# A fused transformer layer stack: constants set at the start, parts of q and k spread one by one, a second matmul beside each of row 0's maxima

### What is the reference?

```python
x = x + attn_a(layernorm(x))     # chosen tokens take the row mirrored along the sequence
x = x + ffn(layernorm(x))        # argmax over 8 centroids; layernorm, 128 -> 512 relu -> 128 per expert
x = x + attn_b(layernorm(x))     # 16 heads of 8
x = x + ffn(layernorm(x))
# attn_b:
q, k, v = split(x @ w_qkv.T)
q, k = rope(q), rope(k)          # x * cos + rot * sin
scores = einsum("blhd,bmhd->bhlm", q, k) / sqrt(8)
out = einsum("bhlm,bmhd->blhd", softmax(scores), v) @ w_out.T
```

### What does the change do?

- The constants of val, q_t[0], k_t[0] and the padding rows are set by VectorE in setup, ahead of its wait for x; q_t[1], q_t[2], k_t[1] and k_t[2] become DMA copies of the first buffers, issued by ScalarE in blocks 2 to 5 of the first experts. GpSimd sets none of them any more, and one `pads` tile serves both routings.
- `kept` holds the parts apart, and `spread` writes and reads each part as soon as it is made.
- Row 0's five projections go to five banks, and VectorE rotates row 0's k from the banks themselves.
- The maxima's three parts go into q_t with two DMAs, not six.
- Beside each of row 0's 64 maxima matmuls stands a second one of the same shape, into a bank that nothing reads.

```diff
-    kept = [[dram(f"kept{n}{k}", (P, 3, L), BF16) for k in range(2)] for n in range(2)]
+    kept = [[dram(f"kept{n}{k}", (3, DH, H, L), BF16) for k in range(2)] for n in range(2)]
...
+                        for k in range(3):
+                            dve.memset(val[k][:], 0.0).then_inc(val_set, 1)
+                        dve.memset(q_t[0][:].bitcast(F32), 0.0).then_inc(rows_set, 1)
+                        dve.memset(k_t[0][:].bitcast(F32), TWO_ONES).then_inc(rows_set, 1)
+                        dve.wait_ge(val_set, 3)
+                        for k in range(3):
+                            by_head = val[k][:, 0:TPB * H * NV].rearrange("p (j h d) -> p j h d", j=TPB, d=NV)
+                            dve.memset(by_head[:, :, :, DH:DH + 1], 1.0).then_inc(val_set, 1)
+                        dve.memset(pads[:, :, 0:2 * D], 0.0).then_inc(rows_set, 1)
...
-            if i < 5:
-                k = (i + 1) // 2
-                if i % 2:
-                    pool.memset(q_t[k][:], 0.0).then_inc(rows_set, 1)
-                else:
-                    pool.memset(k_t[k][:].bitcast(F32), TWO_ONES).then_inc(rows_set, 1)
...
+                            if n == 0 and isinstance(i, int) and 1 < i < RING:
+                                of, k = ((q_t, 1), (q_t, 2), (k_t, 1), (k_t, 2))[i - 2]
+                                act.dma_start(of[k][:], of[0][:]).then_inc(rows_out, 16)
                         over_blocks(act, RING, relu, 0)
+                        if n == 0:
+                            act.wait_ge(rows_out, 64)
...
-                    e.wait_ge(proj_ready, PROJ * b + 2 * k + 2)
-                    o.mark(e.tensor_tensor(by_cos[k][:], raw_t[k][0][:], turn_t[0][:], ALU.mult))
-                    o.run(e.tensor_tensor(by_sin[k][:], raw_t[k][1][:], turn_t[1][:], ALU.mult))
+                    raw = raw_t[k]
+                    if b == 0 and k == 1:
+                        raw = p_s
+                        e.wait_ge(proj_done, 3)
+                    else:
+                        e.wait_ge(proj_ready, PROJ * b + 2 * k + 2)
+                    o.mark(e.tensor_tensor(by_cos[k][:], raw[0][:], turn_t[0][:], ALU.mult))
+                    if b == 0 and k == 1:
+                        e.wait_ge(proj_done, 4)
+                    o.run(e.tensor_tensor(by_sin[k][:], raw[1][:], turn_t[1][:], ALU.mult))
                     o.run(e.tensor_tensor(rest[k][:], by_cos[k][:], by_sin[k][:], ALU.add))
-                    need(e, parts_out[k], 16 * b)
+                    need(e, parts_out[k], 16 * PARTS * b)
                     o.run(e.tensor_copy(parts[k][:, 0, :], rest[k][:]))
+                    e.sem_inc(parts_ready[k], 1)
...
-                    hold(queue, parts_ready[k], b + 1, passed)
                     hold(queue, s_done, GH * STEPS * (b - 2), passed)
...
-                    queue.dma_start(kept[b % 2][k], parts[k][:]).then_inc(parts_out[k], 16)
-                    hold(queue, parts_out[k], 16 * (b + 1), passed)
-                    kept_rows = kept[b % 2][k].rearrange("(a g d) s t -> a s d g t", a=2, d=DH)
-                    for a in range(2):
+                    for part in range(PARTS):
+                        hold(queue, parts_ready[k], PARTS * b + part + 1, passed)
+                        by_row = kept[b % 2][k][part]
+                        queue.dma_start(by_row.rearrange("d g t -> g d t"), parts[k][:, part, :]).then_inc(parts_out[k], 16)
+                        hold(queue, parts_out[k], 16 * (PARTS * b + part + 1), passed)
                         for n in range(6):
-                            at = a * SLOT + n * DH
-                            queue.dma_start(to[at:at + DH, :, :], kept_rows[a, order[n]]).then_inc(rows_in[k], 16)
+                            if order[n] == part:
+                                for a in range(2):
+                                    at = a * SLOT + n * DH
+                                    queue.dma_start(to[at:at + DH, :, :], by_row[:, a * PAIRS:(a + 1) * PAIRS, :])\
+                                        .then_inc(rows_in[k], 16)
...
-                            for k in range(PARTS):
-                                for a in range(2):
-                                    row = a * SLOT + MROW + k
-                                    sp.dma_start(q_t[b % 3][row:row + 1, 4 * part:4 * part + 4, :],
-                                                 neg_t[part][8 * k + 4 * a:8 * k + 4 * a + 4, :]).then_inc(neg_in[part], 16)
+                            for a in range(2):
+                                row = a * SLOT + MROW
+                                sp.dma_start(q_t[b % 3][row:row + PARTS, 4 * part:4 * part + 4, :],
+                                             neg_t[part][4 * PARTS * a:4 * PARTS * (a + 1), :]).then_inc(neg_in[part], 16)
...
+                        def keep_warm(b, j):
+
+                            rows = slice(j % 2 * SLOT, j % 2 * SLOT + MROW)
+                            pe.matmul(p_s[j % 2][:], k_t[b % 3][rows, j, 0:P], q_t[b % 3][rows, j, :], start=True, stop=True)
...
+                            p_proj = p_b
+                            if b == 0:
+                                p_proj = (p_b, p_a, p_s[0], p_s[1], p_o)[i]
+                                reader["b"] = (proj_ready, PROJ)
+                            else:
+                                shared("b", (proj_ready, PROJ * b + i + 1))
...
                                         maxima(b + 1, TPB * s + j)
                                     if valid(c):
                                         scores(b, par, s, j)
+                                    if c == -1:
+                                        keep_warm(b + 1, j)
```

More of the change, by code:

```diff
@@ L191, in build @@
         passed = sem("passed")
-        val_set, rows_set = sem("val_set"), sem("rows_set")
+        val_set, rows_set, rows_out = sem("val_set"), sem("rows_set"), sem("rows_out")
         def setup():
@@ L434, in make_tables @@
             return dve.tensor_copy(block_r[:], blk_s[:, 2, :])
-        def fill_pads(pool, pads, ready):
-            pool.memset(pads[:, :, 0:2 * D], 0.0).then_inc(ready, 1)
-            pool.iota(pads[:, :, 2 * D].bitcast(I32), [[P, pads.shape[1]]], base=T, channel_multiplier=1).then_inc(ready, 1)
         def send_pads(queue, part, rows, pads, pads_known, pads_out):
@@ L472, in route @@
                 tables = table_memory(0, own)
-                pads = sb("pads", [P, E + DUMP, ROW], to=own)
                 p_t = [ps(f"p_t0_{k}", [P, L], to=own) for k in range(2)]
@@ L499, in _ @@
                     def _(sp):
-                        sp.wait_ge(pad_ready, 3)
+                        sp.wait_ge(pad_ready, 2)
                         for each in sorted_rows:
@@ L587, in _ @@
                             chunk(r)
-                        act.wait_ge(pad_ready, 3)
+                        act.wait_ge(pad_ready, 2)
                         send_pads(act, 1, rows, pads, pads_known, pads_out)
@@ L663, in _ @@
                             .then_inc(pad_ready, 1)
-                        fill_pads(pool, pads, pad_ready)
+                        pool.iota(pads[:, :, 2 * D].bitcast(I32), [[P, pads.shape[1]]], base=T, channel_multiplier=1)\
+                            .then_inc(pad_ready, 1)
                         hold(pool, w_in, 48, passed)
@@ L670, in _ @@
                                 .then_inc(wide_ready, 1)
-                        hold(pool, pad_ready, 3, passed)
+                        hold(pool, pad_ready, 2, passed)
                         for i in range(NT):
@@ L847, in send @@
                                                     res[:, k % RING, :], None).then_inc(out_sent[k % RING], 16)
[L848 to L855, removed]
+                        over_blocks(pool, 0, send, 0)
                         for k in range(RING):
@@ L900, in attention @@
                 tables = table_memory(1, own)
-                pads = sb("pads1", [P, E, ROW], to=own)
                 neg = sb("neg", [P, TPB, H], to=own)
                 neg_r = sb("neg_r", [P, TPB, 2, 4], to=own)
-                neg_p = sb("neg_p", [P, TPB, PARTS, 2, 4], BF16, to=own)
+                neg_p = sb("neg_p", [P, TPB, 2, PARTS, 4], BF16, to=own)
                 neg_t = [sb(f"neg_t{k}", [PARTS * 8, L], BF16, to=own) for k in range(2)]
@@ L938, in attention @@
                 tables_step, pads_known = sem("tables_step"), sem("x3_pads_known")
-                pad_ready, pads_out = sem("x3_pad_ready"), sem("x3_pads_out")
+                pads_out = sem("x3_pads_out")
                 taken_set, norm_step_done, h_ready, xn_ready = sem("taken_set"), sem("norm_step_done"), sem("x3_h_ready"), sem("x3_xn_ready")
@@ L1021, in _ @@
                         over_rows(sp, -3, row)
-                        sp.wait_ge(pad_ready, 2)
                         send_pads(sp, 0, rows, pads, pads_known, pads_out)
@@ L1069, in row @@
                         def row(b, par, half, valid, c):
```

(50 more changed lines are left out.)

### What did one profiled run look like?

The page is one execution under the profiler, slowest core; times in us unless marked ns, Lnnn a source line. Parts: engine busy times, 40 slices in busy tenths (PEclk is TensorE's granted clock), DMA queues, the critical chain, the costliest instruction groups (busy, mean ns, idle before and its releaser), DMA issues. The chain is left out here.

```text
span 1479.7 us, 32861 instructions
## 1 busy us (share of the span) xinstructions
PE 1203.0 (81%) x8239; PEld 623.9 (42%) x8240; DVE 1123.5 (76%) x3348; ACT 897.8 (61%) x2012; POOL 662.6 (45%) x772
## 2 busy tenths in 40 slices
PE   5246379994379989989989989999999988839998
PEld 4135369992012223323323323323322322229998
DVE  6898476663388898898899889889889887136665
ACT  3257335561007777777777777777777777705555
POOL 3127775554144234535635635534544521154555
PEclk7555589996559999999999999999999999958999
DMA  8022423330332233133123123223323210023332
GB/s 243 0 84 103 132 74 100 103 101 26 71 65 58 40 64 80 43 53 90 56 53 87 57 65 69 67 58 66 72 54 66 67 44 7 18 73 99 102 103 81
DMA packets 92186, 107.04 MB, mean 72 GB/s; under 512 B 12523, under 2 KB 77348, under 8 KB 92068
## 3 DMA queue, kind: packets, MB, share of 16 engines
q1 hardware_dynamic: 77984, 76.79, 22.3%
q0 software_dynamic: 10752, 26.30, 5.3%
q10 hardware_dynamic: 3332, 2.56, 0.7%
HBM read 61.74 MB, written 43.07 MB: 71 GB/s over the span
## 5 line engine op out<-in xcount | busy, mean ns | idle before, releaser
L1123 DVE TENSOR_REDUCE neg<-p_max 128x1 f32<-128x512 f32 x1024 | 679.2, 682 | 123.4 <-PE p_max L1344 122.4
L1259 ACT ACTIVATE prob<-p_s 128x512 f32<-128x512 f32 x1024 | 563.0, 599 | 239.7 <-PE p_s L1316 232.1
L1344 PE MATMUL p_max<-k_t,q_t 48*128 48x512 bf16 x1024 | 336.4, 397 | 62.0 <-DVE neg L1123 36.4
L1316 PE MATMUL p_s<-q_t,k_t 64*128 64x512 bf16 x1024 | 334.2, 385 | 28.7 <-ACT prob L1259 27.4
L1330 PE MATMUL p_o<-prob,val 128*32 128x512 f32 x2048 | 273.4, 605 | 10.5 <-ACT o_t L1265 9.5
L837 ACT ACTIVATE hid<-p_hid,pack 128x128 f32<-128x128 f32 x576 | 164.2, 368 | 171.5 <-PE p_hid L797 171.5
L1344 PEld LDWEIGHTS p_max<-k_t,q_t 48*128 48x128 bf16 x1024 | 71.8, 94 | 387.5 <-DVE neg L1123 337.5
L797 PE MATMUL p_hid<-xn_t,w_blk 128*128 128x128 f32 x1152 | 157.1, 281 | 4.6 <-DVE w_blk L752 2.5
L806 PE MATMUL p_res<-w_sb,hid 128*128 x1152 | 156.3, 279 | 1.4 <-DVE res L764 1.1
L752 DVE COPY w_blk<-w_sb 128x512 f32 x144 | 74.7, 519 | 103.2 <-PE p_hid L797 78.9
L797 PEld LDWEIGHTS p_hid<-xn_t,w_blk 128*128 128x128 f32 x1152 | 144.4, 197 | 5.6 <-DVE w_blk L752 3.2
(11 more groups left out here) (225 smaller groups left out, 1548.0 us busy)
## 6 DMA issues: line engine op xcount, KB each, us to landing
x_blk<-sorted SPq DMA_DIRECT2D x144, 128.5 KB, 2.0
q_t<-kept SPq DMA_DIRECT2D x192, 64.0 KB
kept<-parts SPq DMA_DIRECT2D x31, 384.0 KB, 2.7
k_t<-kept SPq DMA_DIRECT2D x180, 64.0 KB
xb<-x SPq DMA_DIRECT2D x16, 256.0 KB, 3.8
xr<-x SPq DMA_DIRECT2D x16, 256.0 KB, 3.2
q_t<-neg_t SPq DMA_DIRECT2D x192, 4.0 KB
sorted<-pads SPq DMA_DIRECT2D x2, 1028.0 KB, 7.1
```

What stands on the lines that cost most here:

```text
L1123: dve.tensor_reduce(neg[:, j, 2 * g + a:2 * g + a + 1], max_bank(n)[:], AX.X, ALU.max, negate=True)\
L1259: act.activation(prob[s % 2][:, k, :], p_s[k % 2][:], ACT.Exp, scale=SCALE)\
L1316: pe.matmul(p_s[k % 2][:], k_t[b % 3][rows, h // 2, t * P:(t + 1) * P], q_t[b % 3][rows, h // 2, :], start=True, stop=True).then_inc(s_don ...
L1344: pe.matmul(max_bank(n)[:], q_t[b % 3][rows, g, j * P:(j + 1) * P], k_t[b % 3][rows, g, :], start=True, stop=True).then_inc(max_done, 1)
```

### What were the times without the change?

| | |
|---|---|
| median of 3 runs | 1481.59 us (1480.83 to 1483.22) |
| profiled execution | 1482.0 us, span 1479.7 us |
| busy share of the span | TensorE 81%, VectorE 76%, ScalarE 61%, GpSimd 45% |
| granted TensorE clock, whole span | 0.893 of full |
| granted clock, 185 to 222 us (first experts start) | 0.81 |
| granted clock, 222 to 333 us | 1.00 |
| granted clock, 370 to 444 us (row 0's spread and maxima) | 0.50 |
| granted clock, 444 to 481 us | 0.94 |
| what the DMA engines moved in the first 37 us | 243 GB/s |
| maximum of one tile on VectorE (line 1123), 365 to 444 us | 683 ns mean |

### What was predicted before the run?

Three stretches were taken to set the sum: the lead into attention, the first experts and row 0's maxima. Their gains, 14 + 7 + 4 = 25 us, gave 1456 us, range 1446 to 1467.

### Faster or slower?

Run time went up by 0.94%.

The changed kernel takes 1497.19 us (median of 6 runs, 1490.85 to 1498.99), the kernel before 1482.24 us (1480.83 to 1483.22): a ratio of 1.0094, with a 95% interval of 1.0074 to 1.0114. The forecast was 1456 us.

The account below looks back on a forecast made before the run.

Parts of the forecast that it names:

- three gains: Ahead of the rows: 14 us in the lead into attention, 7 in the first experts, 4 at row 0's maxima.
- The lead: Lead into attention: k's split starts about 4 us earlier, first maxima at about 379 us, 14 us less.
- the overlap: Lead into attention: k's first two parts written and spread while the third is made, leaving one write and two reads.
- The first experts: First experts: six fills leave GpSimd, where TensorE idled 2.03 us beside a stretched weight copy; 7 us less.
- the price of nothing: First experts: the 1 MB copies replacing four fills run beside block loads up to six blocks ahead, costing nothing.
- Row 0's maxima: Row 0: second matmuls fill TensorE's gaps of 0.36 us, so the clock should rise; net 4 us less.
- The start: Before the input lands: fills on VectorE cost up to 1 us; the route's start gives 1.
- the strongest way to slower: Row 0: clock stays at half, 64 second matmuls add 0.61 us each, 39 us; 1500 us total; slower's chance 0.03.

### Why was the prediction wrong?

The forecast was 1456 us; the change took 1497.19, 15 us slower than before. Its three gains were sought ahead of the rows, and the rows were taken to be untouched, although the new spread runs in each of them.

**Main cause, and the missing step: the spread part by part makes the next row's k_t late.** With the whole spread of before put back, the changed kernel took 1482.95 us, and its ratio to before fell from 1.0094 to 0.9998: the loss is gone. With the part-by-part spread alone (and the signals that it needs) put into the kernel before, that one took 1534.60 us. In a row, q's and k's transfers go through one queue. k's three parts are ready before its first write is issued (747.64 and 749.76 us in one row), so cutting it gains nothing there; but each of the three writes has to be waited for, and each has to get past the reads issued before it. From k's first write to its last reads the queue needs 16 us and not 8. The maxima of the next row then wait for k_t (10.1 us in 7 waits, none in the rows before), and TensorE's clock falls behind two of these waits: at 495.63 us it had stood 1.38 us, the granted clock was 1.00 before that and 0.50 from 498 to 501 us, and the maxima matmuls then took 0.60 and not 0.38 us. With the three writes issued together, from row 1 on, no such wait was left and the time was 1486.02 us; with the old 1 KB packets and the three trips kept, it was 1491.28 us and the waits stayed. So the trips are the larger part and the 8 KB packets the smaller.

**The lead: 14 us forecast, nothing measured.** The forecast was that with a bank for each projection k's split starts 4 us earlier, and that its first two parts are written and spread while the third is made. The early start came: VectorE began to rotate k at 358.83 us, for 366.48 before. The step that failed is the overlap: k's third part was ready at 367.76 us, but its write went out at 377.94 only, because the second part's write, issued at 368.11, had to get past the first reads and landed at 376.37. From the stage's first instruction to the first maxima it stayed at 48.65 us, for 48.61 before. In the three traces that keep the five banks but write q and k whole it is 44.31, 46.14 and 47.77 us; in the four that keep both the banks and the parts in row 0, 48.43 to 51.79; and with neither, in the kernel before without and with two more signals, 48.61 and 51.40. By these traces, which differ by some 3 us among kernels with the same lead, the banks gained a few us and the parts lost them again.

Nor were the 24 reads of 64 KB waiting for their issue; they waited for the DMA engines. Before the change k's reads were issued from 378.38 us on, but the trace has their first packet at 384.59 only, when q's last had begun (383.95). The busy share of the 16 engines and the GB/s stand at the end of these rows of the stretches, first before, then after:

```profile
380.00:384.00 4.00, 0.00 (x0) 0.00 (x0) 0.00 (x0) 0.00 (x0) 0.00 (x0) 0.50 0.68 89
384.00:391.00 7.00, 0.00 (x0) 0.00 (x0) 0.00 (x0) 0.00 (x0) 0.00 (x0) 0.50 0.57 119
```

```profile
377.00:385.00 8.00, 0.00 (x0) 0.00 (x0) 0.00 (x0) 0.00 (x0) 0.00 (x0) 0.50 0.56 88
385.00:387.00 2.00, 0.00 (x0) 0.00 (x0) 0.00 (x0) 0.00 (x0) 0.00 (x0) 0.50 0.12 40
```

While reads run, a little over half of the engines are busy in both kernels (0.56 with 8 KB packets, 0.57 with 1 KB ones; 0.68 with a load of x beside them), and the longer packets moved no more (88 GB/s, not 119). Between the parts the share drops to 0.12. The early start is spent on these gaps. The Trainium skill's page "DMA: Bandwidth & Descriptors" (section "Why a DMA increments its semaphore by 16 and not by 1") says that a DMA runs on the largest number of engines, up to 16, that divides the slowest dimension of both its patterns, 8 for these reads into eight partitions; the shares of 0.56 and 0.57 agree, with other transfers beside them.

**The first experts: 7 us forecast, 1.75 measured.** The gain was to come from taking six fills off GpSimd. The fills' cost was read rightly and went (weight copies of 0.43 us). The step that failed is the price of nothing for the four 1 MB copies by DMA in their place. While they ran, all DMA engines were busy (a share of 0.99 to 1.03, for 0.19 in the same stretch before), and the load of one block, issued at 204.45 us, landed at 210.55, where the median is 2.1 us. TensorE waited 1.44 us before one group of matmuls, and the next two took 1.76 and 2.00 us, at the lower clock, for 1.06. Five blocks from 201.98 to 217.69 us took 15.71 us, at the usual 1.90 each 9.5: some 6 us, about what is missing. No run left the copies out, so that they are the whole of it is not shown.

**Row 0's maxima: 4 us forecast, 4.64 measured, and lost again.** The second matmuls were to fill TensorE's gaps so that its clock rises. It rose for part of the stretch (0.61 and 0.62 of full speed over 370 to 444 us, for 0.50), and the 64 maxima took 45.53 us for 50.17. But TensorE then waited 4.63 us for row 1's k_t, late for the reason above, and from the first maxima to the first exponential it was 50.76 us for 50.99. Without the second matmuls the changed kernel took 1493.72 us, no different. With the whole spread, the maxima's six DMAs and one signal put back, so that k_t is in time, that stretch took 46.29 us: there the gain stays.

**The start: up to 1 us forecast, 4.08 measured there, 0.79 left.** The fills that moved to VectorE keep it from x until 11.60 us, not 7.52; by the first experts all but 0.79 us had been made up.

**A second loss, also unforeseen: 6 us from two semaphore increments.** The split by parts makes GpSimd signal three times per rotation. With just these increments added, the kernel before took 1489.16 us, not 1483.15, and rows 4 to 12 took 54.50 us each, not 54.08. With the spread and the maxima's transfers put back, the change took 1483.65 us with three signals and 1477.23 with one. Its fills, banks and second matmuls alone are thus worth 5.9 us (ratio 0.9966, 0.9953 to 0.9980).

The rows show the two losses apart, by one trace each. Rows 0 to 14 take 818.46 us in the changed kernel, 809.78 with the whole spread put back, 810.29 with the maxima's transfers put back besides, 805.54 with one signal as well, and 804.50 before. So of the 13.96 us that the rows lost, some 8 to 9 go with the spread and some 5 with the signals; the rest of what the spread cost lies ahead of them, in the lead and in the wait that took row 0's gain.

Forecast as the strongest way to slower was a clock that stays at half in row 0. It did not: the loss came from the rows behind it.

### What carries over to other kernels?

A helper that runs in the lead and in every later row has to be priced in both; here a spread meant for the lead gained nothing there and cost 14 us in all, most of it in the rows. Cutting a transfer into parts, each with a write that must land, did not pay here, because the parts were made faster than the queue drained: ask what stands in the queue ahead of each write, and which deadline stands behind the last read. Before starting transfers earlier, or putting new ones beside others, see how busy the DMA engines are while they run.

### What did the hardware show that was not expected?

Two semaphore increments on GpSimd in every rotation cost 6 us. The rows suggest that they do so by shifting GpSimd against VectorE; no run made such a shift by other means. Each increment lengthens GpSimd's pause behind a cast from 0.18 to 0.26 us, and so moves its later steps in the row. VectorE is seldom idle there (busy 88% of the time from 655 to 1142 us), and a small copy of its ends with the cast that GpSimd is doing (timeline, first before, then with the two signals alone):

```profile
739.33 0.61 POOL L968 CAST parts<-rest 128x512 bf16<-128x512 f32 x1 [0.17 <-POOL rest L967]
739.74 0.22 DVE L1169 COPY image<-tok_id 128x4 int32<-128x4 int32 x1
```

```profile
745.67 0.61 POOL L969 CAST parts<-rest 128x512 bf16<-128x512 f32 x1 [0.17 <-POOL rest L968]
745.82 0.49 DVE L1171 COPY image<-tok_id 128x4 int32<-128x4 int32 x1
```

Both copies end 0.02 to 0.03 us behind GpSimd's cast (739.96 behind 739.94, 746.31 behind 746.28); the second merely began sooner after the cast did. The Trainium skill's page "SBUF — State Buffer" (section "Who interferes with whom") says that a VectorE copy or cast in a two-port mode and a GpSimd instruction share a pair of ports, which the one that issues first holds for its whole instruction while the other waits; the ends in these rows agree. That this copy runs in such a mode is not shown.

On average over rows 4 to 12, VectorE's first cast of the maxima takes 282 ns with the two signals and not 207, and this copy 440 ns and not 273; together that is 0.32 of the 0.42 us by which a row grew. TensorE's wait behind these steps, some 35 us into a row, was 0.37 to 0.42 us in seven of these nine rows before and 0.50 in two; with the signals it was 0.50 in all nine. In several traces the granted clock then fell to 0.50 for 3.4 us there: twice with the two signals alone, never in the rows of the kernel before, but once also with one signal. How often the clock falls so was not settled, since the wait of 0.50 us mostly passed without a fall.
